# First two heads' values written in place, row maxima from the copies, 16-bit spreads, a whole tile for the last four keys

**Profile.** The page is one execution under the profiler, slowest core; times in us unless marked ns, Lnnn a source line. Parts: engine busy times, 40 slices in busy tenths (PEclk is TensorE's granted clock), DMA queues, the critical chain, the costliest instruction groups (busy, mean ns, idle before and its releaser), DMA issues. The chain is left out here.

```text
span 2713.2 us, 76723 instructions
## 1 busy us (share of the span) xinstructions
PE 2515.9 (93%) x33785; PEld 1680.1 (62%) x33785; DVE 1693.6 (62%) x3186; ACT 1343.7 (50%) x1627; POOL 1841.5 (68%) x1056
## 2 busy tenths in 40 slices
PE   3479999999999999999999999999999999769996
PEld 1236666666666665666566656665666666547884
DVE  8566666666666666666666666666666662338864
ACT  4125554555455555555455555554555555227652
POOL 1127888788878887888788878887888999401001
PEclk9679999999999999999999999999999999879998
DMA  2441314131413141213121312131213000240000
GB/s 81 142 138 41 75 41 122 42 75 41 121 39 78 42 114 47 71 45 106 59 68 48 98 66 69 47 98 66 67 49 97 26 2 2 81 106 1 2 2 11
DMA packets 98494, 171.47 MB, mean 63 GB/s; under 512 B 10280, under 2 KB 87664, under 8 KB 92656
## 3 DMA queue, kind: packets, MB, share of 16 engines
q1 hardware_dynamic: 94864, 162.46, 20.9%
q10 hardware_dynamic: 3296, 4.10, 0.5%
HBM read 100.72 MB, written 65.81 MB: 61 GB/s over the span
## 5 line engine op out<-in xcount | busy, mean ns | idle before, releaser
L518 POOL TENSOR_TENSOR att_prob_low<-att_prob 128x1024 f16<-128x1024 f32 x960 | 1788.8, 1866 | 459.2 <-ACT att_prob L722 375.0
L782 DVE TENSOR_REDUCE att_part<-all_banks 128x1 f32<-128x512 f32 (+1 forms) x1920 | 1242.9, 670 | 704.3 <-PE all_banks L559 686.7
L722 ACT ACTIVATE att_prob<-all_banks 128x1024 f32<-128x1024 f32 x960 | 969.0, 1010 | 825.2 <-PE all_banks L584 805.8
L559 PE MATMUL all_banks<-att_kc,att_qc 128*128 128x512 f16 (+1 forms) x1920 | 720.3, 379 | 44.2 <-DVE att_part L782 22.2
L583 PE MATMUL all_banks<-att_qc,att_kc 128*128 128x512 f16 (+1 forms) x1888 | 719.1, 381 | 0.7 <-issue 0.7
L584 PE MATMUL all_banks<-att_qd,att_kd 128*128 128x512 f16 (+1 forms) x1888 | 719.3, 381 | 0.0
L599 PEld LDWEIGHTS all_banks<-att_v,att_prob 128*128 128x128 bf16 x7552 | 538.8, 99 | 156.4 <-ACT att_prob L722 40.0
L599 PE MATMUL all_banks<-att_v,att_prob 128*128 128x65 f16 x7552 | 595.7, 193 | 29.0 <-ACT att_prob L722 29.0
L601 PE MATMUL all_banks<-att_v,att_prob 128*128 128x64 f16 x7552 | 597.3, 195 | 0.0
L601 PEld LDWEIGHTS all_banks<-att_v,att_prob 128*128 128x128 bf16 x7552 | 507.0, 98 | 100.0 <-issue 1.4
L611 PEld LDWEIGHTS all_banks<-att_v,att_prob_low 128*128 128x128 f16 x7552 | 352.8, 98 | 114.6 <-POOL att_prob_low L518 6.4
(11 more groups left out here) (272 smaller groups left out, 2075.8 us busy)
## 6 DMA issues: line engine op xcount, KB each, us to landing
att_v<-v_all SPq DMA_DIRECT2D x16, 1870.5 KB
att_kc<-k_high SPq DMA_DIRECT2D x32, 928.5 KB, 10.8
v_all<-att_stage_v SPq DMA_DIRECT2D x112, 258.0 KB, 2.5
att_kd<-k_low SPq DMA_DIRECT2D x16, 928.5 KB, 15.3
k_high<-att_stage_h SPq DMA_DIRECT2D x98, 128.0 KB, 1.7
k_low<-att_stage_l SPq DMA_DIRECT2D x98, 128.0 KB, 1.9
prep_ctx<-in_ctx SPq DMA_DIRECT2D x5, 640.0 KB, 9.0
later_ctx<-in_ctx SPq DMA_DIRECT2D x1, 3200.0 KB
```

Of the source, the lines that this page charges most:

```text
L518: pool.tensor_tensor(prob_low[g % NL][0:n, 0:w], p[:, 0:w], p.bitcast(BF16)[:, 1:2 * w:2], op=ALU.subtract).then_inc(low_split, 1)
L559: pe.matmul(X[n % 2][:, 0:kwidth(c)], qc[:, e, j * P:(j + 1) * P], kc[:, e, c * BANK:c * BANK + kwidth(c)], start=True, stop=True).then_in ...
L722: act.activation(o, i, ACT.Exp, scale=SCALE).then_inc(exp_done, 1)
L782: dve.tensor_reduce(part[:, j, c:c + 1], X[n % 2][:, 0:kwidth(c)], axis=AX.X, op=ALU.max)\
```

**Old kernel.**

- time, median of 3 runs: 2712.42 us (2703.23 to 2716.48)
- the profiled execution's own time, its span: 2715.04 us, 2713.2 us
- busy: TensorE, VectorE, ScalarE, GpSimd: 2515.9, 1693.6, 1343.7, 1841.5 us
- attention's first product, first exponential, last normalization: 63.34, 178.72, 2326.1 us
- copy of 128x512 by ScalarE, one (`att_stage_h`, line 686): 585 ns
- low part of 128x1024 by GpSimd, one (line 518): 1866 ns
- granted TensorE clock, 120 to 140 us / 250 to 400 us: 0.59 / 1.00
- TensorE busy, 80 to 100 us / 250 to 400 us: 3.04 of 20 / 149.99 of 150 us

**Computes.**

```python
lat = layer_norm(latents)                 # 1024 x 128
kv_input = concatenate([layer_norm(ctx), lat])   # 7428 x 128
q = lat @ Wq                              # 16 heads of 64
k, v = split(kv_input @ Wkv)
dots = q @ k.T * 64 ** -0.5               # per head: 1024 x 7428
out = softmax(dots) @ v
x = x + out @ Wout
```

**Modification.** In the projection for heads 0 and 1, ScalarE copies each result twice: in 16 bits to the place where the heads read it (`kc`, `qc`, `v`) and in 32 bits to `att`, which is free then; GpSimd makes the low part from the two. Values of heads 0 and 1 don't go to memory. The first slots read 64 partitions of `qc` and `kc`, and two of them follow each projection. The maxima are kept and spread in 16 bits, to 128 partitions of the result. The tile of four keys is scored, exponentiated and split as a whole tile, with zeros in the values' other rows.

```diff
+        FIRST_ORDER = [(j, c) for c in range(K_CHUNKS) for j in range(4)]
+        FIRST_ORDER += [(4, c) for c in range(EARLY - len(FIRST_ORDER))]
+        def first_place(n):
+
+            if n < Q_TASKS:
+                return qc[:, 0, n * BANK:(n + 1) * BANK]
+            return kc[:, 0, (n - Q_TASKS) * BANK:(n - Q_TASKS) * BANK + twidth(n)]
...
-                write_kq(0, n, FIRST_H[n % NF], FIRST_L[n % NF], first_out[n % NF])
+                write_kq(0, n, first_place(n), FIRST_LOW[n % NF], first_high, first_out[n % NF])
+            sp.wait_ge(first_high, 16 * KQ_TASKS)
             for r in range(NF):
-                sp.wait_ge(first_out[r], 32 * len(range(r, KQ_TASKS, NF)))
-            load_kq(0)
-            for n in range(KQ_TASKS, TASKS):
-                write_v(0, n)
-            for r in range(NR):
-                sp.wait_ge(v_out[r], v_writes(1, r))
-            sp.wait_ge(filled, 4)
-            load_v(0)
+                sp.wait_ge(first_out[r], 16 * len(range(r, KQ_TASKS, NF)))
+            half = KEYS // 2
+            sp.dma_start(qc[DH:P, 0, :], q_low[rows(0), :]).then_inc(q_in[0], 16)
+            sp.dma_start(qd[0:DH, 0, 0:HALF], q_high[rows(0), 0:HALF]).then_inc(q_in[0], 16)
+            sp.dma_start(qd[0:DH, 0, HALF:TOKENS], q_high[rows(0), HALF:TOKENS]).then_inc(q_in[0], 16)
+            sp.dma_start(kc[DH:P, 0, 0:half], k_high[rows(0), 0:half]).then_inc(k_in[0], 16)
+            sp.dma_start(kc[DH:P, 0, half:KEYS], k_high[rows(0), half:KEYS]).then_inc(k_in[0], 16)
+            sp.dma_start(kd[0:DH, 0, 0:KEYS], k_low[rows(0), :]).then_inc(k_in[0], 16)
...
-                                sp.wait_ge(low_done, LOW0 + b * UNITS)
+                        if b and not e:
+                            sp.wait_ge(low_done, LOW0 + b * UNITS)
                             load_v(b + 1)
...
-            pool.memset(kd[DH:P, :, :], 1.0 / DH).then_inc(filled, 1)
+            def first_low(n):
+                pool.wait_ge(y_copied, n + 1)
+                full = FIRST_FULL[n % NF]
+                if n < KQ_TASKS:
+                    w = twidth(n)
+                    if n >= NF:
+                        pool.wait_ge(first_out[n % NF], 16 * (n // NF))
+                    pool.tensor_tensor(FIRST_LOW[n % NF][:, 0:w], full[:, 0:w], first_place(n), op=ALU.subtract)\
+                        .then_inc(y_split, 1)
+                    return
+                t0, w = vtiles(n)[0], full_tiles(n)
+                for a in range(2):
+                    y = full[:, 0:w * P].rearrange("p (t a d) -> p a t d", a=2, d=DH)[:, a, :, :]
+                    last = pool.tensor_tensor(v[:, a, t0:t0 + w, DH + 1:VCOLS], y, v[:, a, t0:t0 + w, 0:DH],
+                                              op=ALU.subtract)
+                if w < len(vtiles(n)):
+                    last.then_inc(tail_ready, 1)
+                    pool.wait_ge(tail_ready, 1)
+                    y = full[0:TAIL, w * P:(w + 1) * P].rearrange("p (a d) -> p a d", d=DH)
+                    last = pool.tensor_tensor(v[0:TAIL, :, FULL_TILES, DH + 1:VCOLS], y,
+                                              v[0:TAIL, :, FULL_TILES, 0:DH], op=ALU.subtract)
+                last.then_inc(y_split, 1)
+
+            pool.memset(kd[DH:P, 1, 0:KEYS].bitcast(F32), MEAN_PAIR).then_inc(filled, 1)
             pool.wait_ge(filled, 1)
+            for n in range(Q_TASKS):
+                first_low(n)
+            pool.memset(v[:, :, FULL_TILES, :], 0.0).then_inc(filled, 1)
+            pool.wait_ge(filled, 2)
+            pool.memset(v[0:TAIL, :, FULL_TILES, DH:DH + 1], 1.0).then_inc(v_ready, 1)
+            pool.wait_ge(v_ready, 1)
+            pool.memset(v[:, :, 0:FULL_TILES, DH:DH + 1], 1.0).then_inc(v_ready, 1)
+            for n in range(Q_TASKS, TASKS):
+                if n == KQ_TASKS:
+                    pool.wait_ge(v_ready, 2)
+                first_low(n)
...
-                    n, w = (TAIL, BANK) if g % SIDE == PAIRS else (P, 2 * BANK)
-                    p = prob[g % NP][0:n, :]
+                    w = BANK if g % SIDE == PAIRS else 2 * BANK
+                    p = prob[g % NP][:, :]
...
-                    o = Y[DH:P, x * P:(x + 1) * P]
+                    o = Y[:, x * P:(x + 1) * P]
                     j = 4 * half + x
-                    last = pe.matmul(o, top[:, j:j + 1].to_broadcast([P, DH]), ident[:, :], start=True, stop=True)
+                    last = pe.matmul(o, top[:, j:j + 1].to_broadcast([P, P]), ident_h[:, :], start=True, stop=True)
...
-                    o = S[g % 2][0:n, i * BANK:(i + 1) * BANK]
-                    pe.matmul(o, kc[:, e, t * P:t * P + n], qc[:, e, q], start=True, stop=False)
-                    last = pe.matmul(o, kd[:, e, t * P:t * P + n], qd[:, e, q], start=False, stop=True)
+                    o = S[g % 2][:, i * BANK:(i + 1) * BANK]
+                    pe.matmul(o, kc[:, e, t * P:(t + 1) * P], qc[:, e, q], start=True, stop=False)
+                    last = pe.matmul(o, kd[:, e, t * P:(t + 1) * P], qd[:, e, q], start=False, stop=True)
...
+            def first_task(n):
                 if n >= 4:
-                    pe.wait_ge(y_split, n - 3)
+                    pe.wait_ge(y_copied, n - 3)
...
+            def first_slot(x):
+
+                j, c = FIRST_ORDER[x]
+                if j == 0:
+                    pe.wait_ge(first_copied, Q_TASKS + c + 1)
+                pe.wait_ge(max_taken, 2 + x - 1)
+                pe.matmul(X[x % 2][:, 0:kwidth(c)], qc[0:DH, 0, j * P:(j + 1) * P],
+                          kc[0:DH, 0, c * BANK:c * BANK + kwidth(c)], start=True, stop=True).then_inc(max_scored, 1)
+
+            for n in range(4):
+                first_task(n)
+            for n in range(4, 4 + SLOTS // 4):
+                if n < TASKS:
+                    first_task(n)
+                for x in (2 * n - 8, 2 * n - 7):
+                    first_slot(x)
+            for x in (60, 61):
+                first_slot(x)
             spread_top(0, 0)
-            pe.wait_ge(y_split, TASKS)
+            for x in range(62, 66):
+                first_slot(x)
+            pe.wait_ge(kd_ready, 1)
+            pe.wait_ge(filled, 1)
+            pe.wait_ge(constants, 5)
+            pe.wait_ge(y_copied, TASKS)
+            pe.wait_ge(q_in[0], 48)
+            pe.wait_ge(k_in[0], 48)
             score(0, 0, 0)
+            for x in range(66, 69):
+                first_slot(x)
             score(0, 0, 1)
+            for x in range(69, EARLY):
+                first_slot(x)
             for b in range(HEADS):
...
                 if g % SIDE == PAIRS:
-                    o, i = prob[g % NP][0:TAIL, 0:BANK], S[g % 2][0:TAIL, 0:BANK]
...
+            act.activation(ident_h[:, :], ident[:, :], ACT.Copy).then_inc(ident_ready, 1)
+            for n in range(TASKS):
                 if n >= NF:
-                    act.wait_ge(first_out[n % NF], 32 * (n // NF))
-                copy_kq(0, n, pers.banks[:, n % 4, :], FIRST_H[n % NF])
-            act.wait_ge(filled, 3)
-            for n in range(KQ_TASKS, TASKS):
-                copy_v(0, n, pers.banks[:, n % 4, :])
+                    act.wait_ge(y_split, n - NF + 1)
+                act.wait_ge(y_ready, n + 1)
+                src, full = pers.banks[:, n % 4, :], FIRST_FULL[n % NF]
+                if n < KQ_TASKS:
+                    act.activation(first_place(n), src[:, 0:twidth(n)], ACT.Copy).then_inc(first_copied, 1)
+                    act.activation(full[:, 0:twidth(n)], src[:, 0:twidth(n)], ACT.Copy).then_inc(y_copied, 1)
+                else:
...
+                    if w < len(vtiles(n)):
+                        act.wait_ge(filled, 2)
+                        last = act.activation(v[0:TAIL, :, FULL_TILES, 0:DH],
...
+                    w *= P
+                    last = act.activation(full[:, 0:w], src[:, 0:w], ACT.Copy)
+                    if full_tiles(n) < len(vtiles(n)):
+                    last.then_inc(y_copied, 1)
             place_top(0, 0, 0)
...
+            for k in (kc, kd):
+                dve.memset(k[:, :, KEYS:KEY_TILES * P].bitcast(F32), 0.0).then_inc(constants, 1)
+            dve.memset(kd[DH:P, 0, 0:KEYS].bitcast(F32), MEAN_PAIR).then_inc(kd_ready, 1)
+            for x, (j, c) in enumerate(FIRST_ORDER):
+                dve.wait_ge(max_scored, x + 1)
+                dve.tensor_reduce(part[:, j, c:c + 1], X[x % 2][:, 0:kwidth(c)], axis=AX.X, op=ALU.max)\
+                   .then_inc(max_taken, 1)
+                if x + 1 == SLOTS // 2:
+                    finish_max(0, 0)
```

More of the change, by code:

```diff
@@ L6 @@
+import struct
 from contextlib import ExitStack
@@ L320, in stage_attention @@
     with sc:
-        kc = sc.sb("kc", [P, 2, KEYS], F16)
-        kd = sc.sb("kd", [P, 2, KEYS], F16)
+        kc = sc.sb("kc", [P, 2, KEY_TILES * P], F16)
+        kd = sc.sb("kd", [P, 2, KEY_TILES * P], F16)
         v = sc.sb("v", [P, 2, KEY_TILES, VCOLS], F16)
@@ L333, in stage_attention @@
         part = sc.sb("part", [P, TOKEN_TILES, K_CHUNKS])
```

(124 more changed lines are left out.)

3 lines of the change are left out of this document (removed).

**Outcome.** Run time went down by 3.7%.

The kernel takes 2610.03 us (median of 4, 2607.8 to 2610.82) against 2712.28 us, 102.3 us less; the ratio is 0.9626, 95% interval 0.9601 to 0.9651. The forecast was 2611 us.

What follows compares the result with a forecast made beforehand. The prediction took TensorE to bound the attention heads, behind a prologue of round trips through memory. Gains of 58 + 9 + 28 + 6 = 101 us led from 2712 us to 2611 us, range 2593 to 2634 us.

Steps and rivals of the forecast that it cites:

- The prologue: Ahead of head 0: maxima start from copies left in place; first exponential at about 120 us instead of 178.72, 58 us gained.
- The forecast pace: In the prologue, from about 69 us on: 30 tasks at about 1.6 us each on a mixed clock.
- A smaller term: End of the prologue: spread, placing and scoring take 3.5 us before the first exponential.
- Start of head 0: ScalarE's 9.09 us wait for a small store queued behind key and value loads mostly goes: 9 us gained.
- The strongest way to a slower kernel: Prologue at 1.2 GHz, gaps hold the clock low into the heads: 134 us more, about 2745 us; slower given 0.01.
- The spread: In the heads, on TensorE: four 16-bit products take 0.22 us; 0.9 us saved x 31 = 28 us.
- The tail: In the heads, last four keys as a whole tile: 0.2 us x 32 = 6 us saved on TensorE.
- ScalarE's copies: In the prologue: two copies cost ScalarE about 1.2 us a task and stay hidden.

**Why the prediction was right, with one term too large.**

The kernel became 102.3 us faster (2712.28 to 2610.03), and the main cause is the prologue ahead of head 0, the first of 16 heads: in it TensorE no longer stands idle (21.73 us before) while head 0's keys go to memory and back. With the new spread and whole tile alone, on the old prologue, the kernel took 2672.72 us; so the prologue and the start of head 0 are worth 62.7 us (67 forecast), and the rest 39.2 us (34 forecast), against 2711.92 us for the kernel before in the same rounds.

**The prologue, 58 us forecast, 62.4 us in the trace.** The prediction said that maxima started from copies left in place end the trip through memory and run beside the projections, with the first exponential at 120 us; it came at 116.30 instead of 178.72. Not all of that is the prologue's: with the old prologue and the new spread and tile the first exponential came at 175.46 us, so 59.2 us are, and only 0.9 us of the other 3.3 are read from the spread (3.50 us from its start to the exponential instead of 4.37). Two runs look into it. With all projections first and the maxima behind them the kernel was 23.0 us slower, so 23 us are due to the work lying side by side. With the values of heads 0 and 1 sent through memory again it was 29.6 us slower: ScalarE waited 15.6 us for a value store queued behind key loads, the maxima stopped with it, the first exponential came 23.8 us later, and the wait at the start of head 0, told below, was back. The two losses aren't to be added, as values that wait also hold up the projections beside which the maxima lie. What the trip of queries and keys alone costs wasn't measured; no run put it back by itself. The forecast pace of 1.6 us a task assumed a mixed TensorE clock. It was granted 1.00 from 70 to 110 us, and four maxima, with two projections between, took 2.84 us, 1.42 us a task, close to what VectorE's 0.69 us a maximum allow. Timeline of VectorE after:

```profile
78.08 2.58 DVE L916 TENSOR_REDUCE att_part<-all_banks 128x1 f32<-128x512 f32 x4 [0.27 <-PE all_banks L722]
80.92 2.58 DVE L916 TENSOR_REDUCE att_part<-all_banks 128x1 f32<-128x512 f32 x4 [0.27 <-PE all_banks L722]
```

The first 60 maxima were done at 110.79 us. A smaller term was too short: spread, placing and scoring were put at 3.5 us and took 5.5. Between the spread (111.19 us) and the first score (114.14 us) TensorE's order has four more maxima, each behind VectorE.

**Start of head 0, 9 us forecast, 3.4 us in the trace: the step that missed.** The forecast took the whole of ScalarE's wait for a store queued behind loads as gained. That wait of 9.09 us did go: it stood at 8.96 us in the run with the old prologue, and came back with 8.83 us when the values went through memory. But two things were mis-sized. First, TensorE, which bounds the heads, stood idle for only 7.0 us of it, as its row in the kernel before shows:

```profile
206.05 0.24 PE L599 MATMUL all_banks<-att_v,att_prob 128*128 128x65 f16 x1 [6.99 <-ACT att_prob L722]
```

Second, the new prologue ends with maxima that have no projection left between them. TensorE idles 0.2 to 0.6 us ahead of several of them, where it had no such gap between 70 and 108 us:

```profile
108.73 0.27 PE L722 MATMUL all_banks<-att_kc,att_qc 64*128 64x260 f16 x1 [0.58 <-DVE att_part L916]
109.24 0.62 PE L722 MATMUL all_banks<-att_kc,att_qc 64*128 64x260 f16 x2 [0.24 <-DVE att_part L916]
110.04 1.19 PE L722 MATMUL all_banks<-att_kc,att_qc 64*128 64x260 f16 x3 [0.19 <-DVE att_part L916]
111.19 0.38 PE L612 MATMUL all_banks<-att_ident_h,att_top 128*128 128x128 f16 x4
...
112.29 1.91 PE L722 MATMUL all_banks<-att_kc,att_qc 64*128 64x512 f16 x3 [0.21 <-DVE att_part L916]
114.14 0.61 PE L627 MATMUL all_banks<-att_qc,att_kc 128*128 128x512 f16 x1
```

The granted clock falls from 1.00 to 0.62 at 110 to 120 us and 0.70 at 120 to 130 us, and head 0's first scores run at 1.2 GHz. With idle products put in there the clock stayed at 1.00 and the kernel took 2606.96 us, 3.1 us less; from first exponential to first normalization there were 70.9 us instead of 74.5. Those 3.6 us and the 2.1 us between ScalarE's wait and TensorE's together are about the missing 5.6. The Trainium skill, "TensorE: Matmul & The Clock Gate", section "What's actually happening", says that the clock is halved when the array has been idle and full when it has been busy; by that rule, the run with idle products agrees, at 1.00 against 0.62, though TensorE's gaps here were short ones, of 0.6 us at most. The strongest way to a slower kernel that the prediction named, a clock that stays low all through head 0, didn't come about: after the change the clock is back at 1.00 from 130 us on.

**The spread, 28 us forecast, 26.3 us measured.** The spread brings each query's maximum to the row that the score subtracts. With the 32-bit spread back alone the kernel took 2636.33 us. Four products take 1.02 us in 32 bits and 0.22 us in 16, on a TensorE that is busy for 149.99 of 150 us, 32 times. The same page of the Trainium skill, section "Wait — 56ns, not 53.3ns?", gives 55.6 ns between products of 128 columns at the full clock; 0.22 us for four agrees.

**The tail, 6 us forecast, 4.5 us measured.** The tile of the last four keys is now scored as a whole tile. With four partitions back alone the kernel took 2614.55 us, but with runs from 2610.6 to 2617.79 us. The trace shows the steps into and out of the 4-column products, 0.31 us instead of 0.22, and 4.8 us in the 25 half heads without a long wait for transfers. The forecast counted 0.2 us in all 32; that the others have it too isn't shown, and the times alone, whose ranges overlap by 0.2 us, don't show the effect.

**Not foreseen, 5.1 us behind the attention.** The profile before has 387.1 us there, after 382.0, and the six kernels of the experiments have between 380.4 and 383.2, the one with the old prologue (381.2) too. So it isn't the prologue. TensorE's idle time ahead of one group of products of the expert layers, with nothing to wait for that the profile shows, was 12.5 us before, 4.4 us after and 3.6 us with the new heads on the old prologue. Why is open; no run was made for it, there is one profile of the kernel before, of an execution 2.8 us above the median, and the 18 times of that kernel scatter from 2702.85 to 2717.62 us. With the 4.4 us by which the first exponential beat its forecast, this hides the 5.6 us that the start of head 0 fell short. That the total came within 1 us of the forecast is luck; its terms didn't.

**What to carry to other kernels.**

Cut two profiles at events that both have (here the first exponential and the normalizations) and compare stretch by stretch: a total within 1 us of the forecast hid three errors of 4 to 6 us. A wait of one engine is worth what the engine that bounds the stage loses by it (9.09 us on ScalarE were 6.99 us on TensorE), and an engine whose work becomes sparse ahead of a stage can start that stage at the lower clock. Ahead of a loop that is bound by one engine, each microsecond of prologue counts whole; look first for results that go through memory only to come back, and for small stores queued behind large loads. Where the bound engine is never idle, an operation's cost is the step between starts: the spread's 0.9 us a half head, read from a pair of rows, gave 28 us against 26.3 measured.

**What the runs showed of the hardware.**

- A product with 4 weight columns between products with 128 costs 0.1 us at each edge: its weights, and those of the product behind it, are loaded when the product starts and not under the one before (250.11 and 250.64 us in the run with four partitions back). Between equal shapes the step is 0.22 us.
- The granted clock, at 1.00 from 70 to 110 us, is at 0.62 in the 10 us behind it; what TensorE did before it fell was single products for maxima with idle gaps of 0.2 to 0.6 us. With all projections first, the maxima alone at 1.2 GHz kept VectorE's pace, 0.71 us each, the same as at 2.4 GHz between projections (2.84 us for four).
- ScalarE's copies of 128x512 last 0.60 us each in the records but start every 0.48 us when none waits, so two take 0.96 us from start to start, where the forecast had 1.2.
- A half head without a wait for transfers repeats from kernel to kernel (the second one takes 64.42 us after, with the new spread and tile alone and with idle products), while every fourth, with large loads on the way, scatters from 70.6 to 74.5 us. An effect of 5 us has to be read against that scatter.
